# VectorE's second tile output one step later, and the mixing two steps later

## The chip, the cores and the metric

The kernel runs on one core of one Trainium2 chip. The metric is the device time of the whole program in microseconds, lower is better. The kernel before took 807.76 us in the median of three runs (805.2 to 822.42).

## The reference, cut to what matters

One gated cross-attention layer (grouped heads, softmax over 128 context rows) followed by a mixture of experts in which each of 32 x 128 = 4096 tokens goes to two of eight experts. Only the second half is touched here.

```
x  = x + tanh(g_xattn) * attention(layernorm(x), ctx, ctx)
z  = layernorm(x)
logits = tanh(z @ Wg1.T) @ Wg2.T;  two largest per token, softmax over these two
up   = z @ Wup[e].T + bup[e]            # 512 -> 256
h    = silu(up)
down = h @ Wdown[e].T + bdown[e]        # 256 -> 512
out  = x + tanh(g_ffn) * sum over the two chosen e of score * down
```

## The kernel before, in words

The program has two phases. In the first, 32 blocks of 128 tokens go through the attention; POOL scatters each normalized token twice into a table in DRAM that is sorted by expert ("slots"). In the second, 78 tiles of 128 rows of this table (49 for the first 21 blocks, 29 for the other 11) go through their expert, and each result tile is stored to DRAM ("expert_out"). When all 49 tiles of the first part are stored, POOL gathers the two result rows of each token of the first 21 blocks back, and these blocks are mixed with the residual while the other tiles still run. The last 11 blocks are gathered and mixed at the end.

The second phase is written out step by step (`tile_pipeline`, steps s = 0 to 81), each engine with its own `tile_step`, and a tile t passes through the steps t to t + 4:

- SP at step s: load tile s from the slots into `z_s` (L342; a ring of four buffers, the row comes from a table that is read first), then wait for `y_done` of tile s - 4 and store `y_sb` of it (L376), then, where blocks are mixed, store a mixed block (L390) and load the residual `r_in` of a later one (L363), which waits until an earlier block's store has landed.
- PE at step s: transpose tile s - 1 (L1105, called ft here), transpose the hidden tile s - 3 (L1112, ht), twelve matmuls of the first product of tile s - 2 (L1121 to L1123, up), six matmuls of the second product of tile s - 3 (L1134 to L1136, dn).
- ACT at step s: `hh` of tile s - 3 (L619), `zh` of tile s - 1 (L624), tanh of tile s - 2 (L629), and the scaling of a gathered tile `y2` (L634).
- VectorE at step s: `hl` of tile s - 3 (L886), `zl` of tile s - 1 (L892), u = up + bias of tile s - 2 (L901), then, when ACT's tanh of u is there, h = (tanh + 1) * u of tile s - 2 (L905), then y = 0.5 * dn + bias of tile s - 3 (L914). Behind these stand, in some steps, one piece of the tables of the second part or of the weights of the choices (`tables`, `weights_of_choices`), and in later steps the mixing (L927).

`hh` and `hl` are the high and the low part of the transposed hidden tile; dn needs both. `zh` and `zl` are the same for the transposed input tile, and up needs both. Mixing goes by a list written out ahead: block m of 21 is mixed in step MIX0 + m * (81 - MIX0) // 20, with MIX0 = 56. POOL's gathers do not go by that list: they wait for the stores of the 49 tiles and for free buffers (three of them).

Each engine works through its instructions in order, and a wait holds all that stand behind it on the same engine. SP is such a queue too: it is `sp.wait_ge(y_done, t + 1)` in its `tile_step` that stands between the load of one tile and the load of the next.

Of the kernel before, what the change touches and what calls it, by code (L numbers as in the profile page):

```python
# [19 lines left out]
ALU = mybir.AluOpType  # L20
# [4 lines left out]
B, S, D = 32, 128, 512  # L25
KV, G, HD = 8, 4, 16
H = KV * G
E, HE = 8, 256
# [8 lines left out]
NTILES = tuple(2 * n + E - 1 for _, n in SPLIT)  # L37
TILE0 = (0, NTILES[0])
TILES = sum(NTILES)
# [8 lines left out]
LOOP0 = 12  # L48
YRING = 3
RRING = 4  # L50
MIX0 = NTILES[0] + 7
RING = 4


def valid(b, n=B):

    return not isinstance(b, int) or 0 <= b < n


def wait(eng, sem, value):  # L60

    if not isinstance(value, int) or value > 0:
        eng.wait_ge(sem, value)
# [29 lines left out]
def mixed_at(s):  # L93

    return [m for m in range(NA) if isinstance(s, int) and MIX0 + m * (TILES + 3 - MIX0) // (NA - 1) == s]


def block_kernel(nc, x_d, ctx_d, gx_d, gf_d, wg1_d, wg2_d, w_d, bup_d, bdn_d, out_d):
# [5 lines left out]
    with top:  # L104
        def sb(name, shape, dt, stack=top):
            return stack.enter_context(nc.sbuf_tensor(name, shape, dt))

        def sem(name):
            return top.enter_context(nc.semaphore(name))
# [91 lines left out]
        bup = sb("bup", [P, E * HE], F32, p23)  # L201
        bdn = sb("bdn", [P, E * D], F32, p23)
# [10 lines left out]
        u_sb = [sb(f"u_sb{i}", [P, HE], F32, p2) for i in range(2)]  # L213
# [3 lines left out]
        y_sb = [sb(f"y_sb{i}", [P, D], F32, p2) for i in range(2)]  # L217
# [16 lines left out]
        bank = [s_ps[:, 0:512], s_ps[:, 512:1024], st_ps[:, 0:512], st_ps[:, 512:1024],  # L234
                bank_q[:, :], bank_a[:, :], bank_b[:, :], bank_c[:, :]]
# [29 lines left out]
        bup_loaded, bdn_loaded, scatter_over = sem("bup_loaded"), sem("bdn_loaded"), sem("scatter_over")  # L265
# [6 lines left out]
        ht_done, hh_done, hl_done, dn_done, y_done = (sem(n) for n in ("ht_done", "hh_done", "hl_done", "dn_done", "y_done"))  # L272
        y_stored = [sem(f"y_stored{i}") for i in range(2)]
# [12 lines left out]
        def expert_of(eng, t):  # L286

            return eng.value_load(tab_e[0:1, bass.ds(t, 1)], min_val=0, max_val=E - 1)
# [3 lines left out]
        def ring2(b, p, per=16):  # L292

            return (b - p) * (per // 2) + per
# [345 lines left out]
        def _(dve):  # L640
            v = nc.vector
# [99 lines left out]
            def weights_of_choices(n):  # L741

                if n == 0:
                    dve.wait_ge(exp2_done, 1)
                    then(v.tensor_scalar(coef[0][:, :], egap[:, :], 1.0, None, ALU.add))
                if n == 1:
                    then(v.reciprocal(coef[0][:, :], coef[0][:, :]))
                if n == 2:
                    dve.wait_ge(gate_ready, 1)
                    then(v.tensor_scalar(coef[0][:, :], coef[0][:, :], gates[:, 1:2], None, ALU.mult))  # L750
                if n == 3:
                    v.tensor_tensor(coef[1][:, :], coef[0][:, :], egap[:, :], ALU.mult).then_inc(coef_step, 1)
# [118 lines left out]
            dve.wait_ge(phase1_over, 4)  # L871
            dve.wait_ge(tab_done[0], 2)

            expert = [None, None]

            def tile_step(s, u, fresh):
                expert[1] = expert[0]
                if isinstance(s, int) and s - 2 == NTILES[0]:
                    dve.wait_ge(tab_done[1], 2)
                if valid(s - 2, TILES):  # L880
                    expert[0] = expert_of(dve, s - 2)
                t, p = s - 3, (u - 3) % 2
                if valid(t, TILES):
                    dve.wait_ge(hh_done, t + 1)
                    wait(dve, dn_done, t - 1)
                    v.tensor_tensor(hl[p][:, :], bank[4 + p][:, 0:HE], hh[p][:, :].bitcast(F32),  # L886
                                    ALU.subtract).then_inc(hl_done, 1)
                t, p = s - 1, (u - 1) % 2
                if valid(t, TILES):
                    dve.wait_ge(zh_done, t + 1)  # L890
                    wait(dve, up_done, t - 1)
                    v.tensor_tensor(zl[p][:, :], bank[p][:, :], zh[p][:, :].bitcast(F32),  # L892
                                    ALU.subtract).then_inc(zl_done, 1)
                t, p = s - 2, (u - 2) % 2
                if valid(t, TILES):
                    e = expert[0]
                    if isinstance(t, int) and t == 0:
                        dve.wait_ge(bup_loaded, 16)
                    dve.wait_ge(up_done, t + 1)
                    wait(dve, tanh_done, t - 1)  # L900
                    v.tensor_tensor(u_sb[p][:, :], bank[2 + p][:, 0:HE], bup[:, bass.ds(e * HE, HE)],  # L901
                                    ALU.add).then_inc(u_done, 1)
                    dve.wait_ge(tanh_done, t + 1)
                    wait(dve, ht_done, t - 1)
                    v.scalar_tensor_tensor(t_sb[p][:, :], t_sb[p][:, :], 1.0, u_sb[p][:, :], ALU.add,  # L905
                                           ALU.mult).then_inc(h_done, 1)
                t, p = s - 3, (u - 3) % 2
                if valid(t, TILES):
                    e = expert_of(dve, t) if fresh else expert[1]
                    if isinstance(t, int) and t == 0:  # L910
                        dve.wait_ge(bdn_loaded, 16)
                    dve.wait_ge(dn_done, t + 1)
                    wait(dve, y_stored[p], ring2(t - 2, p))
                    v.scalar_tensor_tensor(y_sb[p][:, :], bank[6 + p][:, :], 0.5, bdn[:, bass.ds(e * D, D)],  # L914
                                           ALU.mult, ALU.add).then_inc(y_done, 1)
                if s == 6:
                    tables(0, 15)
                if 8 <= s < 12:
                    weights_of_choices(s - 8)
                if 14 <= s < 30:  # L920
                    tables(1, s - 14)
                for m in mixed_at(s):
                    if m == 0:
                        dve.wait_ge(coef_step, 1)
                    dve.wait_ge(r_loaded[m % RRING], 16 * (m // RRING + 1))
                    dve.wait_ge(y1_loaded[m % YRING], 16 * (m // YRING + 1))
                    v.scalar_tensor_tensor(r_in[m % RRING][:, :], y1[m % YRING][:, :], coef[0][:, m:m + 1],  # L927
                                           r_in[m % RRING][:, :], ALU.mult, ALU.add).then_inc(mix1, 1)

            tile_pipeline(dve, tile_step)  # L930

            for i in range(NB):
# [240 lines left out]
```

## Time and profile before

| what | us |
|---|---|
| median of 3 runs | 807.76 |
| lowest, highest | 805.2, 822.42 |
| profiled execution | 814.38 |
| its span, first to last instruction | 812.5 |
| busy: PE, VectorE, ACT, POOL | 685.7, 562.3, 380.6, 293.3 |

The profile names the engines PE (matmul), PEld (TensorE's weight load), DVE (VectorE), ACT, POOL and SP; SPq is SP's queue of DMA issues. Times in rows of the trace are microseconds from the start of the span. In a row of the timeline, the first number is the start and the second the duration; in brackets stands how long the engine was idle before it and what ended that. A transfer's row is its issue, not its landing. Matmuls overlap each other, so a busy PE is not PE at its peak. The second phase reaches from about 456 us to the end; its tiles end at about 774 us.

### The profile page before, as it was taken

The page shows a single profiled execution, that of the slowest core. Times are in us where ns is not written, and L with a number is a line of the kernel's source. Part 1 is how long each engine was busy: PE and PEld are TensorE (multiplying, and loading weights), DVE is VectorE, ACT ScalarE, POOL GpSimd, SP SyncE. Part 2 cuts the span into 40 slices and gives each one's busy share as a digit, 9 for nine tenths or more (in the row PEclk, how much of TensorE's full clock was granted, in tenths as well). Part 3 has the DMA queues.
Part 4 walks back from the last instruction along what each step waited for, and adds up shares of the span by engine and source line. Part 5 has one row for each costly group of instructions (what it writes and reads, how often), then busy time and mean ns, then how long its engine had stood idle before and what let it go on. Part 6 is the DMA issues. An engine that isn't in the chain of part 4 may idle for free.

```text
span 812.5 us, 17880 instructions
## 1 busy us (share of the span) xinstructions
PE 685.7 (84%) x5232; PEld 463.7 (57%) x5232; DVE 562.3 (69%) x1541; ACT 380.6 (47%) x706; POOL 293.3 (36%) x406
## 2 busy tenths in 40 slices
PE   3788999999999999998898699989999979899700
PEld 2444544544445454554433588778999967677600
DVE  3567877877778777788863477666777747677635
ACT  2366666666666666666643133323333324344300
POOL 4123545445454454544433300000000026665465
PEclk9999999999999999999986599999999989999965
DMA  5532434434344343443221844444455458989898
GB/s 166 188 94 87 137 124 140 141 116 133 119 136 134 121 136 119 136 149 109 91 79 65 310 141 137 138 123 134 149 160 192 157 169 284 308 300 316 290 336 291
DMA packets 67847, 135.15 MB, mean 166 GB/s; under 512 B 8640, under 2 KB 12736, under 8 KB 67520
## 3 DMA queue, kind: packets, MB, share of 16 engines
q1 hardware_dynamic: 57088, 100.69, 37.9%
q0 software_dynamic: 10240, 33.56, 11.7%
q8 instruction: 37, 0.61, 0.3%
q14 instruction: 34, 0.28, 0.1%
q10 hardware_dynamic: 448, 0.02, 0.0%
HBM read 76.04 MB, written 58.20 MB: 165 GB/s over the span
## 4 chain that ended last, share of the span: by engine, by line
PE 62%; DVE 16%; issue 8%; DMA 4%; POOL 3%; SPq 2%; DVEq 1%; another core or an unknown queue 1%; ACT 1%; PEld 0%; POOLq 0%; PEldq 0%; ACTq 0%
PE s_ps L988 12%; DVE nmax L770 9%; PE bank_a L967 8%; PE st_ps L1011 7%; PE bank_c L1028 3%; DMA z_s<-slots 3%; PE st_ps L1121 3%; PE bank_b L976 3%; PE st_ps L1122 3%; PE st_ps L1123 3%; PE s_ps L1105 3%; POOL y_late L525 2%; PE st_ps L1019 2%; PE bank_c L1134 2%; PE bank_b L1134 2%
## 5 line engine op out<-in xcount | busy, mean ns | idle before, releaser
L770 DVE TENSOR_REDUCE nmax<-s_ps 128x8 f32<-128x1024 f32 x128 | 156.3, 1221 | 90.5 <-PE s_ps L988 85.3
L988 PE MATMUL s_ps<-k_t,q_t 32*128 32x256 f32 x1024 | 152.9, 417 | 39.0 <-DVE nmax L770 36.2
L556 ACT ACTIVATE probs<-st_ps 128x1024 f32<-128x1024 f32 x128 | 131.1, 1024 | 114.4 <-PE st_ps L1019 112.4
L1011 PE MATMUL st_ps<-q_t,k_t 32*128 32x512 f32 x512 | 147.9, 653 | 0.8 <-ACT probs L556 0.7
L988 PEld LDWEIGHTS s_ps<-k_t,q_t 32*128 32x128 f32 x1024 | 91.7, 192 | 89.5 <-DVE nmax L770 47.1
L504 POOL DMA_INDIRECT y<-expert_out,rows_all x42 | 40.4, 963 | 200.2 <-DMA expert_out<-y_sb 190.5
L1121 PE MATMUL st_ps<-w_hi,zh 128*128 x312 | 96.1, 308 | 0.7 <-DVE zl L892 0.7
L1122 PE MATMUL st_ps<-w_lo,zh 128*128 x312 | 89.0, 285 | 0.0
L1123 PE MATMUL st_ps<-w_hi,zl 128*128 x312 | 88.7, 284 | 0.0
L629 ACT ACTIVATE t_sb<-u_sb 128x256 f32<-128x256 f32 x78 | 32.6, 418 | 102.4 <-DVE u_sb L901 98.6
L967 PE MATMUL bank_a<-probs,v_aug 128*32 128x512 f32 x512 | 70.8, 624 | 0.0
L481 POOL DMA_INDIRECT slots<-z,slot_i x64 | 64.3, 1005 | 16.4 <-issue 16.1
L1121 PEld LDWEIGHTS st_ps<-w_hi,zh 128*128 128x128 f32 x312 | 60.8, 195 | 1.1 <-issue 1.1
L1122 PEld LDWEIGHTS st_ps<-w_lo,zh 128*128 128x128 f32 x312 | 61.0, 195 | 0.0
L1105 PE MATMUL s_ps<-ident_f,z_s 128*128 128x128 f32 x312 | 49.6, 284 | 13.2 <-DMA z_s<-slots 9.9
L1123 PEld LDWEIGHTS st_ps<-w_hi,zl 128*128 128x128 f32 x312 | 60.5, 194 | 0.0
L905 DVE SCALAR_TENSOR_TENSOR t_sb<-t_sb,u_sb 128x256 f32<-128x256 f32 x78 | 33.2, 426 | 37.8 <-ACT t_sb L629 36.3
L892 DVE TENSOR_TENSOR zl<-s_ps,zh 128x512 fp32r<-128x512 f32 x78 | 53.7, 688 | 5.2 <-ACT zh L624 2.2
L1105 PEld LDWEIGHTS s_ps<-ident_f,z_s 128*128 128x128 f32 x312 | 39.3, 146 | 27.3 <-DMA z_s<-slots 13.5
L472 POOL TENSOR_TENSOR x_res<-x_res,z 128x512 f32<-128x512 f32 x32 | 40.5, 1267 | 30.0 <-DVE z L663 30.0
L1019 PE MATMUL st_ps<-nm_t,pick 32*128 32x512 bf16 x256 | 50.6, 382 | 0.0
L624 ACT ACTIVATE zh<-s_ps 128x512 fp32r<-128x512 f32 x78 | 46.3, 593 | 1.2 <-PE s_ps L1105 0.9
(149 smaller groups left out, 1421.5 us busy)
## 6 DMA issues: line engine op xcount, KB each, us to landing
z_s<-slots SPq DMA_DIRECT2D x78, 256.0 KB
expert_out<-y_sb SPq DMA_DIRECT2D x78, 256.0 KB
x_in<-in_x SPq DMA_DIRECT2D x32, 256.0 KB, 2.6
wst<-in_w SPq DMA_DIRECT2D x32, 256.0 KB, 2.7
x_res<-in_x SPq DMA_DIRECT2D x32, 256.0 KB
x_scratch<-x_res SPq DMA_DIRECT2D x32, 256.0 KB, 2.0
r_in<-x_scratch SPq DMA_DIRECT2D x21, 256.0 KB, 5.6
out<-r_in SPq DMA_DIRECT2D x21, 256.0 KB
```

Source lines behind the costliest of these rows:

```text
L481: g.indirect_dma_start(out=slots_d[int(split_at(b7))], out_offset=bass.IndirectOffsetOnAxis(ap=slot_i[q7][:, j:j + 1], axis=0), in_=z[q7][ ...
L556: a.activation(out, st_ps[:, :].rearrange("t (k n) -> t k n", k=2), ACT.Exp, scale=HD ** -0.5).then_inc(exp_done[half], 1)
L770: v.tensor_reduce(out, s_ps[:, :].rearrange("s (r g c t) -> s r g c t", r=2, g=2, c=2), X_AXIS, ALU.max, negate=True).then_inc(max_done, 1)
L892: v.tensor_tensor(zl[p][:, :], bank[p][:, :], zh[p][:, :].bitcast(F32), ALU.subtract).then_inc(zl_done, 1)
L967: last = t_.matmul(bank_a[32 * j:32 * j + 32, :], v_aug[r][:, 32 * k:32 * k + 32], probs[:, k * G * S:(k + 1) * G * S], start=True, stop=True,
L988: last = t_.matmul(s_ps[:, HALF * rr + 2 * P * gg:HALF * rr + 2 * P * (gg + 1)], q_t[r2][row:row + ROWS32, P * g_:P * (g_ + 1)], k_t[r2][r ...
L1011: t_.matmul(st_ps[:, HALF * rr:HALF * (rr + 1)], k_t[r][row:row + ROWS32, P * i:P * (i + 1)], q_t[r][row:row + ROWS32, :], start=True, sto ...
L1019: last = t_.matmul(st_ps[:, HALF * rr:HALF * (rr + 1)], pick[i][row:row + ROWS32, :], nm_t[p][row:row + ROWS32, :], start=False, stop=True ...
L1105: last = t_.transpose(bank[p][:, P * c:P * c + P], z_s[r][:, P * c:P * c + P], ident_f[:, :])
L1121: t_.matmul(o, zh[p][:, P * c:P * c + P], w_hi[:, cols], start=(c == 0), stop=False)
L1122: t_.matmul(o, zh[p][:, P * c:P * c + P], w_lo[:, cols], start=False, stop=False)
L1123: last = t_.matmul(o, zl[p][:, P * c:P * c + P], w_hi[:, cols], start=False, stop=(c == DC - 1))
```

## The change

In VectorE's `tile_step`, y of tile s - 4 (instead of s - 3) is computed, and it stands between u and h of tile s - 2 instead of behind h. Its operands and waits are the same for a given tile. The expert number of a tile is kept for two steps longer. MIX0 becomes 58. SP's program is unchanged: it still stores y of tile s - 4 in step s, behind the load of tile s and ahead of the load of tile s + 1.

```diff
-MIX0 = NTILES[0] + 7
+MIX0 = NTILES[0] + 9
...
-            expert = [None, None]
+            expert = {}
 
             def tile_step(s, u, fresh):
...
                 if valid(s - 2, TILES):
-                    expert[0] = expert_of(dve, s - 2)
+                    expert[s - 2] = expert_of(dve, s - 2)
...
                     dve.wait_ge(up_done, t + 1)
                     wait(dve, tanh_done, t - 1)
-                    v.tensor_tensor(u_sb[p][:, :], bank[2 + p][:, 0:HE], bup[:, bass.ds(e * HE, HE)],
+                    v.tensor_tensor(u_sb[p][:, :], bank[2 + p][:, 0:HE], bup[:, bass.ds(expert[t] * HE, HE)],
                                     ALU.add).then_inc(u_done, 1)
+                t, p = s - 4, u % 2
+                if valid(t, TILES):
+                    if t == 0:
+                        dve.wait_ge(bdn_loaded, 16)
+                    dve.wait_ge(dn_done, t + 1)
+                    wait(dve, y_stored[p], ring2(t - 2, p))
+                    v.scalar_tensor_tensor(y_sb[p][:, :], bank[6 + p][:, :], 0.5, bdn[:, bass.ds(expert[t] * D, D)],
+                                           ALU.mult, ALU.add).then_inc(y_done, 1)
+                t, p = s - 2, (u - 2) % 2
+                if valid(t, TILES):
                     dve.wait_ge(tanh_done, t + 1)
                     wait(dve, ht_done, t - 1)
                     v.scalar_tensor_tensor(t_sb[p][:, :], t_sb[p][:, :], 1.0, u_sb[p][:, :], ALU.add,
                                            ALU.mult).then_inc(h_done, 1)
-                t, p = s - 3, (u - 3) % 2
-                if valid(t, TILES):
...
-                    dve.wait_ge(dn_done, t + 1)
-                    wait(dve, y_stored[p], ring2(t - 2, p))
-                    v.scalar_tensor_tensor(y_sb[p][:, :], bank[6 + p][:, :], 0.5, bdn[:, bass.ds(e * D, D)],
-                                           ALU.mult, ALU.add).then_inc(y_done, 1)
```

## Rows read from the trace of the kernel before

**Rows 1.** Busy time by stretch: engines' us (instructions), granted clock, DMA share, GB/s.

```profile
600.00:620.00 20.00, 20.00 (x143) 18.29 (x142) 15.11 (x30) 7.45 (x18) 0.00 (x0) 1.00 0.65 209
740.00:760.00 20.00, 16.57 (x112) 13.94 (x111) 13.79 (x28) 8.10 (x18) 12.73 (x12) 1.00 0.96 324
```

**Rows 2.** Timeline of one quiet step, without tables or mixing.

```profile
617.35 0.59 PEld L1105 LDWEIGHTS s_ps<-ident_f,z_s 128*128 128x128 f32 x4
617.41 0.43 DVE L905 SCALAR_TENSOR_TENSOR t_sb<-t_sb,u_sb 128x256 f32<-128x256 f32 x1 [0.48 <-ACT t_sb L629]
...
617.89 0.69 DVE L914 SCALAR_TENSOR_TENSOR y_sb<-bank_b,bdn 128x512 f32<-128x512 f32 x1
617.91 0.25 PEld L1112 LDWEIGHTS bank_a<-ident_f,t_sb 128*128 128x128 f32 x2
...
618.61 0.33 SPq L376 DMA_DIRECT2D expert_out<-y_sb  x1
...
619.67 0.34 SPq L342 DMA_DIRECT2D z_s<-slots  x1
619.95 0.42 DVE L901 TENSOR_TENSOR u_sb<-st_ps,bup 128x256 f32<-128x256 f32 x1
...
620.80 0.59 PEld L1105 LDWEIGHTS s_ps<-ident_f,z_s 128*128 128x128 f32 x4
```

**Rows 3.** Timeline of one step with a piece of the tables.

```profile
536.78 0.69 DVE L914 SCALAR_TENSOR_TENSOR y_sb<-bank_b,bdn 128x512 f32<-128x512 f32 x1 [0.22 <-PE bank_b L1136]
...
537.39 0.39 DVE L715 TENSOR_TENSOR pastw<-past,drop 128x232 f32<-128x232 f32 x1
...
538.53 0.42 DVE L886 TENSOR_TENSOR hl<-bank_a,hh 128x256 fp32r<-128x256 f32 x1 [0.75 <-DVE pastw L715]
...
539.20 0.50 PE L1134 MATMUL bank_c<-w_hi,hh 128*128 x1 [0.51 <-DVE hl L886]
...
539.47 0.42 DVE L901 TENSOR_TENSOR u_sb<-st_ps,bup 128x256 f32<-128x256 f32 x1
```

**Rows 4.** Timeline of PEld: starts of the 21 steps that hold the tables, first and last.

```profile
484.91 0.59 PEld L1105 LDWEIGHTS s_ps<-ident_f,z_s 128*128 128x128 f32 x4
...
568.90 0.59 PEld L1105 LDWEIGHTS s_ps<-ident_f,z_s 128*128 128x128 f32 x4
```

**Rows 5.** Timeline: first full step of the tiles, and ACT's longest wait, at the first gathers.

```profile
471.10 0.59 PEld L1105 LDWEIGHTS s_ps<-ident_f,z_s 128*128 128x128 f32 x4
...
658.02 0.38 ACT L619 ACTIVATE hh<-bank_a 128x256 fp32r<-128x256 f32 x1 [5.56 <-remote]
```

**Rows 6.** Timeline of PEld: starts of the 20 mixing steps, first and last.

```profile
673.66 0.59 PEld L1105 LDWEIGHTS s_ps<-ident_f,z_s 128*128 128x128 f32 x4
...
761.44 0.59 PEld L1105 LDWEIGHTS s_ps<-ident_f,z_s 128*128 128x128 f32 x4
```

**Rows 7.** Timeline of a stretch among them.

```profile
722.22 0.34 SPq L342 DMA_DIRECT2D z_s<-slots  x1
...
727.01 0.33 SPq L376 DMA_DIRECT2D expert_out<-y_sb  x1
...
727.71 0.42 PEld L1105 LDWEIGHTS s_ps<-ident_f,z_s 128*128 128x128 f32 x4 [2.01 <-DMA z_s<-slots]
...
730.14 0.42 DVE L901 TENSOR_TENSOR u_sb<-st_ps,bup 128x256 f32<-128x256 f32 x1
...
731.22 0.01 SPq L342 DMA_DIRECT2D z_s<-slots  x1
```

**Rows 8.** Loads of x_in (L306) from 100 to 400 us: issue to landing.

```profile
DMA to landing us min/median/max: 2.4/2.6/3.5
```

**Rows 9.** Loads of r_in (L363), all 21: issue to landing.

```profile
DMA to landing us min/median/max: 3.1/5.6/6.0
```

**Rows 10.** Groups of instructions, the mixing's line: busy us, mean ns, idle before.

```profile
L927 DVE SCALAR_TENSOR_TENSOR r_in<-y,coef,r_in 128x512 f32<-128x512 f32 x21 | 15.6, 743 | 0.0
```

**Rows 11.** DMA issues of the tile load; the other tile transfers have its shape.

```profile
z_s<-slots SPq DMA_DIRECT2D x78, 256.0 KB
```

More of the change, by code:

```diff
@@ L872, in _ @@
             dve.wait_ge(tab_done[0], 2)
-            expert = [None, None]
+            expert = {}
             def tile_step(s, u, fresh):
-                expert[1] = expert[0]
-                if isinstance(s, int) and s - 2 == NTILES[0]:
+                if s - 2 == NTILES[0]:
                     dve.wait_ge(tab_done[1], 2)
                 if valid(s - 2, TILES):
-                    expert[0] = expert_of(dve, s - 2)
+                    expert[s - 2] = expert_of(dve, s - 2)
                 t, p = s - 3, (u - 3) % 2
@@ L895, in tile_step @@
                 if valid(t, TILES):
-                    e = expert[0]
-                    if isinstance(t, int) and t == 0:
+                    if t == 0:
                         dve.wait_ge(bup_loaded, 16)
@@ L900, in tile_step @@
                     wait(dve, tanh_done, t - 1)
-                    v.tensor_tensor(u_sb[p][:, :], bank[2 + p][:, 0:HE], bup[:, bass.ds(e * HE, HE)],
+                    v.tensor_tensor(u_sb[p][:, :], bank[2 + p][:, 0:HE], bup[:, bass.ds(expert[t] * HE, HE)],
                                     ALU.add).then_inc(u_done, 1)
+                t, p = s - 4, u % 2
+                if valid(t, TILES):
+                    if t == 0:
+                        dve.wait_ge(bdn_loaded, 16)
[5 more added lines that the diff above has]
+                if valid(t, TILES):
                     dve.wait_ge(tanh_done, t + 1)
@@ L906, in tile_step @@
                                            ALU.mult).then_inc(h_done, 1)
-                t, p = s - 3, (u - 3) % 2
-                if valid(t, TILES):
-                    e = expert_of(dve, t) if fresh else expert[1]
-                    if isinstance(t, int) and t == 0:
-                        dve.wait_ge(bdn_loaded, 16)
-                    dve.wait_ge(dn_done, t + 1)
-                    wait(dve, y_stored[p], ring2(t - 2, p))
-                    v.scalar_tensor_tensor(y_sb[p][:, :], bank[6 + p][:, :], 0.5, bdn[:, bass.ds(e * D, D)],
-                                           ALU.mult, ALU.add).then_inc(y_done, 1)
                 if s == 6:
```

## The prediction, made before the changed kernel ran

> **What bounds the kernel now.** I read three views: busy time by stretch, to see where PE is full; the timeline of one step in each kind of stretch; the landing times of transfers. In the quiet stretch PE is busy all the time (20.00 of 20 us) and the DMA engines 65% [rows 1]. A step takes 3.45 us there, from one ft to the next, and nothing but PE's own work fills it [rows 2]. VectorE waits 0.48 us for tanh in it [rows 2]. Two other kinds of step are longer. The 21 steps that hold the tables take 83.99 us [rows 4] where 21 quiet ones would take 72.5 (21 x 3.45); 17 of them carry the 11.5 us, 0.68 each: y waits for the end of dn, the piece of table comes behind y, hl behind the table, and PE waits 0.51 us for hl [rows 3]. The 20 mixing steps take 87.78 us, 4.39 each [rows 6]; there PE waits for tile loads, 2.01 us in the one shown [rows 7], and the DMA engines are busy 96% at 324 GB/s [rows 1].
>
> **VectorE's part.** Nothing is added: the same instructions run in another order. The wait for tanh goes, since y takes 0.61 us where 0.48 were idle. In a quiet step this is a loss, because u to h is a chain through PE: h, then ht, then up, then the next u. Before: u, 0.46 to tanh, h 0.43; ht starts 0.07 after h's end (617.84 to 617.91), and the next u 2.04 after ht [rows 2]. After: u to y 0.47 (0.42 and the 0.05 that lies between h's end and y), y to h 0.61 (y to the next in [rows 3]), h 0.43, then 0.07 and 2.04: 3.62 us a step. The 2.04 holds a stretch in which PE waited for nothing, so this is an upper value, and 3.45 the lower.
>
> In a table step VectorE works without a pause: hl to u 0.94, table to hl 1.14 [rows 3], u to y 0.47, y to h 0.61, h to table 0.48: 3.64 us, against 4.13 before. That is the gain, 0.49 x 17 = 8.3 us at most.
>
> **SP's part.** y is not only computed later, its store is, and SP stands before that store with the next load behind it. Before: SP stored y 1.26 us into the step (618.61 against ft at 617.35), 0.03 after y's end, and issued the load 1.06 later, 2.32 us into the step [rows 2]. That load is for the ft two steps on, at 6.91: 4.59 us of lead. After: u starts 2.60 us into the step [rows 2], or 2.43 where ft had been waiting (727.71 to 730.14) [rows 7]; y starts 0.47 on, takes 0.69, the store follows in 0.03 and the load in 1.06: 4.68. So the lead falls to 2.2 us, and two steps take 4.68 plus the landing. No row has a landing of z_s in the quiet stretch; the same shape as x_in landed in 2.4 to 3.5, median 2.6 [rows 8], r_in in 3.1 at least [rows 9]. I take 2.6, the row nearest in traffic: 7.28 / 2 = 3.64 us a step. With 2.2 or less the load costs nothing; with 3.1 it makes 3.89.
>
> From the first full step at 471.10 [rows 5] to 673.66 [rows 6] are 53 steps and 202.6 us: 182.9 of quiet steps, 11.5 of tables, and 8.2 left, most of it at the first gathers, where ACT waits 5.56 us [rows 5]. After: 53 x 3.64 + 8.2 = 201.1, **1.5 us less**. Low end: 36 x 3.45 + 17 x 3.64 + 8.2 = 194.3 (8.3 less); high end: 53 x 3.89 + 8.2 = 214.4 (11.8 more).
>
> **The mixing steps.** Here the same lead is lost, and more stands in SP's queue between store and load: the store of a mixed block, the load of a residual, and its wait for an earlier store; together 4.21 us from store to load in [rows 7] (727.01 to 731.22), against 1.06 + 0.34 + 0.43 = 1.83 from issue times alone. The load took 5.49 to ft (722.22 to 727.71) [rows 7]. Before, VectorE stored y regardless of when the next tile came, so this cycle ran over three steps. After, y stands behind u, and u behind that tile: over two. Two steps take 2.43 + 0.47 + 0.69 + 0.03 = 3.62, plus 1.83 to 4.21, plus a landing of 3.1 to 5.5. I take 2.6, below the middle, since a longer step gives the blocks' stores more time to land, and 4.3, the middle: 10.5 / 2 = 5.26 us. Two of the 20 steps no longer mix. 2 x 3.64 + 18 x 5.26 = 102.0 against 87.8: **14.2 more**. Ends: 18 x 4.28 + 7.3 = 84.3 (3.5 less) but the bytes forbid less than 89, third rival; 18 x 6.66 + 7.3 = 127.2 (39 more).
>
> **Without a cost, and why.** The mixing two steps later gives nothing: VectorE never waited for a gathered block or a residual (idle 0.0 before 21) [rows 10]; the last mixing stays in the last step, so POOL's additions, ACT's scalings, and SP's issues of 21 blocks lie in 24 steps instead of 26. POOL's gathers wait for stores, not for this list; the first shifts with y of tile 48, inside the 8.2. Before h there now stands y's wait for dn (ended a step before) and for its buffer's store (issued two steps before); h, ht and PE stand behind it. Covered while a store lands within about 6.5 us (two steps less 0.7); beyond, all of it is paid. PE's dn needs y of two tiles before: about 2 us to spare. The last tile's y waits for the last dn as before, so the tail keeps its time.
>
> **Sum.** -1.5 + 14.2 = 12.7 us on 814.4, the profiled execution: 827.1. That one lies 6.6 us above the median of 807.76; on the median it is **820 us**.
>
> **Against a rule of the skill.** The trace shows the load 1.06 us behind the store in one queue [rows 2], so the store's semaphore times the load. The Trainium skill, "DMA: Bandwidth & Descriptors", section "Issuing engines are not separate DMA queues", says that DMAs from all engines run on the same 16 DMA engines and that issuing from several saves only the issuing time. By it the order in SP's queue hardly counts, and what counts is bytes: the third rival's time.
>
> **Rivals.** First, **tables win**: landings of 2.2 us or less in the quiet stretch, none of the 5.56 us wait at the gathers again, mixing steps unchanged. 8.3 less on the median of 807.8: 799; with the 8.2 gone too, 791. For it: the shortest x_in is 2.4 [rows 8]; against it: its median. Chance 0.14.
>
> Second, **the saturated cycle**, slower: in the mixing steps store to load stays at 3.0 (the middle) and the landing at 5.5, as the 96% suggests: 12.1 / 2 = 6.06 a step, 18 x 6.06 + 7.3 = 116.4, 28.6 more; 835 with the 1.5. It decides by itself from 5.36 us a step on, where the mixing costs 16 more. For it: r_in's median of 5.6 [rows 9]; against it: longer steps move fewer bytes a us. Chance 0.27.
>
> Third, **bytes alone**: the mixing stretch is bound by 16 full engines, and a load issued later meets a shorter queue. Per step 2 + 4 x 0.91 transfers of 256 KB [rows 11], 1.48 MB at 324 GB/s [rows 1]: 4.56 us, 18 x 4.56 + 7.3 = 89.4, 1.6 more, which the 1.5 cancels: 808. Chance 0.16.
>
> **How the numbers follow.** The forecast keeps 0.43. About 2% (16 us) is what a measurement of this kernel can tell from no change. Slower by more: the saturated cycle, and 0.4 of the forecast's chance, where mixing steps exceed 5.36: 0.27 + 0.17 = 0.44. Faster by more: the part of the first rival in which the gathers' wait goes too: 0.05. Within: 0.51. The forecast's own range is 812 to 830 (mixing steps of 4.8 to 5.8); the 8 in 10 range reaches from 801, inside the first rival, to 841, the second with quiet landings of 2.8.
>
> **What would show it.** The tanh wait gone from VectorE; quiet steps of 3.6 to 3.7 us with PE idle ahead of ft (a load that ends last) or of ht (h); table steps equal to them; SP's store about 3.7 us into the step; ft waiting for z_s in most mixing steps, at 5.3 us each, with DMA below 96%. Wrong if quiet steps stay at 3.45, if the lead of the loads does not shrink, or if y waits for its buffer's store.

## The result, and the profile after

The changed kernel takes 831.84 us (median of 10 runs, 818.85 to 843.11), the kernel before 807.98 beside it (10 runs, 803.62 to 822.42). The ratio is **1.0219 (95%: 1.0161 to 1.0276)**: slower, and whether by more than 2% the interval leaves open. It is not the quotient of the two medians, since it leaves out the longest executions of either kernel. 820 had been forecast; the time lies inside the range of 801 to 841. The profiled execution is one of the longer, 841.98 us with a span of 840.2, so its stages add up to more than the ratio gives.

Start with the stages, the timeline of PE's weight loads, at the starts of ft: of tile 4 (tiles are counted from 0, as in the program), of tile 57 (the first of the 20 steps that the forecast compared), of tile 59 (two steps later, as the list of mixing is), and of tile 77.

```profile
472.20 0.58 PEld L1104 LDWEIGHTS s_ps<-ident_f,z_s 128*128 128x128 f32 x4
...
687.52 0.43 PEld L1104 LDWEIGHTS s_ps<-ident_f,z_s 128*128 128x128 f32 x4 [1.10 <-DMA z_s<-slots]
...
696.37 0.42 PEld L1104 LDWEIGHTS s_ps<-ident_f,z_s 128*128 128x128 f32 x4 [2.14 <-DMA z_s<-slots]
...
785.03 0.52 PEld L1104 LDWEIGHTS s_ps<-ident_f,z_s 128*128 128x128 f32 x4
```

The 53 steps from tile 4 take 215.3 us against 202.6 [rows 5, 6], the next 20 steps 97.5 against 87.8 [rows 6], and what follows 55.2 (840.2 - 785.03) against 51.1 (812.5 - 761.44). With 1.1 in front of tile 4 this is 12.7 + 9.7 + 4.1 + 1.1 = 27.6, the difference of the spans within 0.1.

Now the waits of the changed kernel, a line for each that waits and what it waits for: us in all, times, the longest.

```profile
DVE hl L885 <- ACT hh L619: 98.9, 71, 3.2
...
PEld s_ps L1104 <- DMA z_s<-slots: 64.2, 53, 3.6
```

VectorE's wait for tanh, 0.48 us in the quiet step of [rows 2], has no line any more. In its place PE waits for tile loads, 64.2 us in 53 waits (before: 13.5 in 8), and VectorE for the ACT that stands behind PE. In the chain of waits the share of the tile loads rises from 2.9% to 11.7%. A quiet window of the changed kernel, with the columns of [rows 1]:

```profile
600.00:620.00 20.00, 17.68 (x120) 15.04 (x119) 11.95 (x25) 6.46 (x15) 0.00 (x0) 1.00 0.51 159
```

PE was full in the quiet window before; now 2.3 us of 20 are idle, and the DMA engines, at 51% instead of 65%, are not the reason: they wait for an issue. The timeline of some quiet steps of the changed kernel (start, us, engine, instruction) shows whose:

```profile
576.54 0.34 SPq L342 DMA_DIRECT2D z_s<-slots  x1
...
577.88 0.42 DVE L899 TENSOR_TENSOR u_sb<-st_ps,bup 128x256 f32<-128x256 f32 x1
...
578.22 0.68 DVE L907 SCALAR_TENSOR_TENSOR y_sb<-bank_c,bdn 128x512 f32<-128x512 f32 x1
...
578.82 0.41 DVE L913 SCALAR_TENSOR_TENSOR t_sb<-t_sb,u_sb 128x256 f32<-128x256 f32 x1
578.92 0.33 SPq L376 DMA_DIRECT2D expert_out<-y_sb  x1
580.00 0.34 SPq L342 DMA_DIRECT2D z_s<-slots  x1
580.18 0.42 PEld L1104 LDWEIGHTS s_ps<-ident_f,z_s 128*128 128x128 f32 x4 [1.49 <-DMA z_s<-slots]
...
583.49 0.59 PEld L1104 LDWEIGHTS s_ps<-ident_f,z_s 128*128 128x128 f32 x4
...
588.20 0.34 SPq L342 DMA_DIRECT2D z_s<-slots  x1
...
591.01 0.42 PEld L1104 LDWEIGHTS s_ps<-ident_f,z_s 128*128 128x128 f32 x4 [0.33 <-DMA z_s<-slots]
```

Read the order u, y, h on VectorE, then SP: the store 0.02 behind y's end, the load 1.08 behind the store. From ft at 583.49 to the load at 588.20 are 4.71 us, where 2.32 were before [rows 2]; ft follows that load by 2.81. The load at 576.54 took 3.64, and PE waited 1.49 us for it; which loads are late is the third question below.

### The profile page after: what moved, and what is told of

Its sections match the earlier page's. It is cut to its first block, busy times and chain, and to the rows that moved or that the text cites. A ratio compares the mean times of both kernels' runs of the same rounds, so it can differ in the third digit from the quotient of the medians.

```text
span 840.2 us, 17880 instructions
## 1 busy us (share of the span) xinstructions
PE 689.4 (82%) x5232; PEld 459.9 (55%) x5232; DVE 553.0 (66%) x1541; ACT 379.9 (45%) x706; POOL 293.0 (35%) x406
## 3 DMA queue, kind: packets, MB, share of 16 engines
q0 software_dynamic: 10240, 33.56, 11.7%
## 4 chain that ended last, share of the span: by engine, by line
PE 52%; DVE 14%; DMA 14%; issue 8%; SPq 6%; POOL 3%; ACT 1%; DVEq 1%; another core or an unknown queue 1%; POOLq 0%; ACTq 0%
PE s_ps L987 12%; DMA z_s<-slots 12%; DVE nmax L770 8%; PE bank_a L966 7%; PE st_ps L1010 7%; PE bank_c L1027 3%; PE s_ps L1104 3%; PE bank_b L975 3%; DVE y_sb L907 3%; SPq L340 3%; PE st_ps L1018 3%; POOL y_late L525 2%; PE st_ps L1120 2%; PE st_ps L1122 2%; PE st_ps L1121 2%
## 5 line engine op out<-in xcount | busy, mean ns | idle before, releaser
L1104 PE MATMUL s_ps<-ident_f,z_s 128*128 128x128 f32 x312 | 51.3, 289 | 43.5 <-DMA z_s<-slots 42.0
L1104 PEld LDWEIGHTS s_ps<-ident_f,z_s 128*128 128x128 f32 x312 | 35.9, 145 | 68.6 <-DMA z_s<-slots 64.2
L885 DVE TENSOR_TENSOR hl<-bank_a,hh 128x256 fp32r<-128x256 f32 x39 | 16.6, 424 | 68.5 <-ACT hh L619 63.9
L619 ACT ACTIVATE hh<-bank_a 128x256 fp32r<-128x256 f32 x39 | 15.0, 384 | 74.1 <-PE bank_a L1111 74.1
```

The source lines that it names most:

```text
L1104: last = t_.transpose(bank[p][:, P * c:P * c + P], z_s[r][:, P * c:P * c + P], ident_f[:, :])
```

## The experiments

Theory: the order on VectorE delays SP's store of y, the load behind it in SP's queue is late, and PE waits. Rivals: the mixing that begins two steps later is the cause; or the chain from u over h and PE to the next u is too long. Each ratio is against the kernel before, run on the same chip.

**The load one tile earlier, in the changed kernel.** SP loads tile s + 1 in step s; the ring of four holds it.

```diff
+LEAD = 1
...
-                t, r = s, u % RING
+                t, r = s + LEAD, (u + LEAD) % RING
```

> The changed kernel, but SP loads tile s + 1 instead of tile s in step s, so each load is issued ahead of the store that it stood behind. Theory (the later store of y delays the next load, two steps take 4.6 us plus a landing): the cycle now runs over three steps and no longer decides; steps without mixing fall from 4.06 us to 3.45 to 3.65, table steps to 3.65, mixing steps from 4.7 to about 4.5 (bytes); about 800 us, 0.99 of the kernel before. Rival A (the order on VectorE itself costs, u to h through PE, 3.62 us a step): quiet steps stay at 3.6 or more, PE waits ahead of ht, about 810 us. Rival B (late stores of y or the shorter list of mixing cost by themselves): stays near 825 us.

Measured: 800.79 us, **0.985 (0.9791 to 0.991)**. The steps that had grown from 3.46 to 4.00 us are at 3.47, those with tables at 3.53. PE is full again in the quiet window, as the busy times of this kernel show:

```profile
600.00:620.00 20.00, 20.00 (x138) 17.80 (x137) 13.75 (x29) 7.09 (x17) 0.00 (x0) 1.00 0.65 198
```

So all of the loss before the mixing was the late load. The order itself costs nothing there, and the chain through h does not bind: PE is full with the same order on VectorE.

**The mixing later, alone, in the kernel before.**

```diff
-MIX0 = NTILES[0] + 7
+MIX0 = NTILES[0] + 9
```

> The kernel before with MIX0 = 58 alone; VectorE's order as before. Theory: the mixing two steps later neither gains nor loses, since VectorE never waited for a gathered block and the last mixing stays in the last step: 805 to 811 us, ratio 1.00. Rival (the same 21 blocks in 24 instead of 26 steps crowd the transfers): mixing steps of 5 us, 815 to 820 us, ratio 1.01 or more.

Measured: 809.44 us, 0.9996 (0.9962 to 1.003). By itself it is worth nothing.

**The order alone**: the changed kernel with MIX0 as before.

```diff
-MIX0 = NTILES[0] + 9
+MIX0 = NTILES[0] + 7
```

> The changed kernel with MIX0 = 56 again: VectorE's order alone. Theory: the whole loss is the order's, with all loads behind the later store: 822 to 830 us, ratio 1.02, steps without mixing at 4.0 us, mixing steps at 4.6 to 4.8. Rival (the list of mixing is part of the loss): 812 to 818 us, ratio 1.01.

Measured: 832.63 us, 1.0168 (1.0092 to 1.0244). The interval overlaps that of the whole change: the order makes the loss. The sizes expected of the steps did not come: in this profile the 53 steps take 206.3 us and the next 20 105.6 (215.3 and 97.5 in the changed kernel). So the loss can fall in either stretch; why it moved was not tried.

**The load one tile earlier, in the kernel before**, the edit of the first experiment.

> The kernel before, with SP loading tile s + 1 in step s; VectorE's order and MIX0 as before. Theory: the quiet and the table steps keep their 3.45 and 4.13 us, since there the loads were early enough; PE's waits for tiles in the mixing steps fall from about 1 us a step, and these are then bound by bytes, 4.2 to 4.4 us each instead of 4.4: 803 to 808 us. Rival (loads are bound by the 16 engines' rate wherever they are issued): no change at all, 808 us, the same waits for z_s.

Measured: 802.15 us, 0.9895 (0.9843 to 0.9948). Its steps up to the mixing are those of the kernel before to the hundredth (3.46 quiet, 3.97 with tables, read from u to u over 20 steps of either kind), since 4.59 us of lead were enough there; its 20 mixing steps take 80.1 us instead of 87.8. In them the kernel before was bound by late loads too, not by bytes alone: the same 20 tiles go through in less time, with the DMA engines at 96% instead of 92%, as the windows of the 20 steps from ft to ft show, first of the kernel before, then of this one (the last but one number is the DMA engines' share):

```profile
673.66:761.44 87.78, 75.34 (x481) 63.85 (x480) 60.18 (x116) 35.51 (x77) 53.07 (x50) 0.98 0.92 311
```

```profile
669.83:749.80 79.97, 74.84 (x482) 63.23 (x481) 59.53 (x117) 35.65 (x77) 51.25 (x49) 1.00 0.96 331
```

**Both: the new order, the load one tile earlier, MIX0 as before.** The first experiment with MIX0 = NTILES[0] + 7.

> The changed order, SP loading tile s + 1 in step s, and MIX0 = 56 again. Theory (steps without mixing are PE's alone, the mixing is bound by bytes): 189 us from the third to the 56th u as with the load ahead and MIX0 = 58, and 80 to 84 us of mixing as in the kernel before with the load ahead: 794 to 800 us, ratio 0.98. Rival (with faster steps the gathers start too late for step 56, and VectorE waits for the first blocks): mixing 87 us, 800 us or more.

Measured: 789.56 us, **0.969 (0.9643 to 0.9738)**, faster. Against the kernel before with the same early load (0.9895) the new order now gains 2%: in the profiles the steps with tables go from 3.97 to 3.53 (20 of them, 8.8 us) and the ten steps around the first gathers from 42.6 to 38.3. Against the first experiment the mixing begins two steps earlier, and mixing and tail are 8.0 us shorter in the profiles (87.7 + 51.4 against 83.3 + 47.8). So the later mixing costs once the loads are on time, though it made no difference in the kernel before; why was not tried.

**The load two tiles earlier**, LEAD = 2, otherwise the same.

> As the one before, with SP loading tile s + 2 in step s. Theory (one tile of lead is enough outside the mixing, and there bytes bound): within 0.5% of the one before. Rival (lead is still short in the mixing steps): 3 to 5 us faster.

Measured: 788.32 us, 0.9694 (0.9636 to 0.9752). PE waits for no load at all any more (12.5 us in the one with one tile), and the ratio is the same. The profile is of the fastest of its six executions (782.86) and has 76.3 us for the 20 mixing steps, where the one with one tile has 83.3; so whether the last waits for loads cost anything is not shown. This and the one before are the best versions of all.

**What makes every fourth load late.** Up to the gathers every fourth load of the changed kernel takes 3.6 to 4.5 us, the others 2.6 to 2.9 where PE waits for them, but for two (tiles 17 and 18: 3.17 and 3.44). The trace shows a transfer of instructions (queue q8, one of 16 KB) in every fourth step. The DMA view of the late load at 480.67, from its issue to before its landing, and of the load of the same tile in the order-alone kernel, which was not late; queue, kind, packets, MB, share of the engines:

```profile
q1 hardware_dynamic: 235, 0.42, 54.2%
q8 instruction: 1, 0.02, 2.6%
```

```profile
q1 hardware_dynamic: 233, 0.41, 49.0%
q8 instruction: 1, 0.02, 2.1%
```

The same transfer is in both; what differs is when it starts. The starts of these transfers in the traces, for the loads of the tiles before the gathers (two that started at 3.17 and 3.68 us are left out, since PE did not wait for those loads):

| start after the load's issue | kernel, loads | landing (issue to ft) |
|---|---|---|
| 0.67 to 1.32 us | changed, 12 | 3.56 to 4.48 |
| 0.70 to 1.37 | PE's start moved (below), 12 | 3.37 to 4.03 |
| 0.77 to 1.91 | changed, again (below), 11 | 3.55 to 4.74 |
| 1.70 | waits on POOL (below), 1 | 4.40 |
| 2.32 | changed, again, 1 | 2.85 |
| 2.05 to 2.57 | waits on POOL, 10 | 2.60 to 2.78 |
| 2.05 to 3.01 | order alone, 11 | 2.53 to 2.81 in ten, 4.59 in one |

Three runs were made on it. The changed kernel again:

> The changed kernel once more, for a second profile. In the first, tile loads of the quiet stretch land in 2.6 to 2.9 us, but every fourth takes 3.6 to 4.5, and in each of these an instruction transfer of 16 KB starts 0.9 to 1.3 us after the load's issue; steps take 4.0 us. With the order alone the same instruction transfers start 2.1 us or later after the issue, no load is late, and steps take 3.65. Theory (a matter of phase, locked for one execution): this profile shows one of the two, with quiet steps of 3.65 or of 4.0 us, and which one goes with where the instruction transfers fall. Rival (another cause, fixed in the program): 4.0 again, with late loads that have no instruction transfer beside them, or none late with one.

Measured: 840.51 us median (822.02 to 845.52), with the pattern of the first profile.

The changed kernel with PE's program put off by 40 waits at its start:

```diff
-            pe.wait_ge(const_ready, 24)
+            for _ in range(40):
+                pe.wait_ge(const_ready, 24)
```

> The changed kernel with 40 more waits, all already fulfilled, ahead of PE's first: PE's program is moved by 40 instructions against its transfers of instructions, two thirds of a step (some 60 instructions a step). Theory: the transfers of 16 KB then start at another point of the step, away from 0.9 to 1.3 us after a load's issue; loads land in 2.6 to 2.9, quiet steps take 3.65 us, the whole 815 to 820 us. Rival (phase is not set by the program's place): as the changed kernel, quiet steps of 3.65 or 4.0 by chance, 820 to 840 us.

Measured: 836.81 us, 1.018 (1.0092 to 1.0268). PE's first matmul starts at 8.10 us instead of 6.80, so the waits ran, yet the transfers start where they did against the loads: 0.70 to 1.37 us behind them. A shift of PE's program by these 40 waits does not move them.

Then more instructions for POOL to fetch, in the changed kernel and in the one at 0.969: 64 waits on what is long done, in each of 42 steps.

```diff
             pool.wait_ge(rows_done, 1)
+            for t in range(6, 48):
+                pool.wait_ge(h_done, t)
+                for _ in range(64):
+                    pool.wait_ge(h_done, 1)
```

> The changed kernel with 64 more waits, all already fulfilled, on POOL in each step from 6 to 47, where POOL has no work: some 2,700 instructions more to be brought in, over the quiet and the table stretch alone. Theory (a transfer of instructions beside a tile load makes it late, and the late load is paid by PE since the lead is gone): more loads of 3.4 us or more, quiet steps of 4.2 us or more instead of 4.0, 5 to 15 us longer in this stretch. Rival (the instruction transfers only stand where PE waits anyway): quiet steps stay at 4.0 us.

> The same 2,700 waits on POOL in the kernel with the changed order, the load one tile ahead and MIX0 = 56. Theory: the loads have 3.5 us more, late ones are hidden, steps stay at 3.47 us, 787 to 793 us as without them. Rival (the waits or their transfers cost by themselves, apart from the loads): as much longer as the other kernel is.

Measured: 833.82 us, 1.0307 (1.0269 to 1.0346), and 818.12 us, 1.0122 (1.0073 to 1.0172). As a test of the loads both failed. The transfers of q8 stayed at 37; only another queue grew, from 34 to 45 transfers of 8 KB, as the list of queues of either shows:

```profile
q14 instruction: 45, 0.37, 0.1%
```

In the first of the two the q8 transfers came to start later, and its steps with tables take 3.70 us, not 4.02; the second has the steps of the version without the waits (3.53 and 3.47). The totals speak of something else: POOL was slower at its waits than the steps, and began its gathers at 675.70 and 672.91 us, where the kernel before does at 649.38 and the changed one at 666.44. In the second, whose like without the waits begins them at 635.84, the ten steps at the gathers grew from 38.3 to 66.5 us, and that is nearly all it lost. POOL's timeline at its first gather, in the one and the other:

```profile
675.70 0.98 POOL L508 DMA_INDIRECT y<-expert_out,rows_all  x1 [222.16 <-issue]
```

```profile
672.91 0.98 POOL L509 DMA_INDIRECT y<-expert_out,rows_all  x1 [219.87 <-issue]
```

So an early transfer goes with a late load in 36 loads of 36, and a later one with a load on time in 21 of 22. (Eleven further loads that PE waited for took 3.03 to 3.77 with no such transfer in them, eight of them of tiles 17 and 18; what made these late is open.) Nothing that was tried moved the transfer alone, but the traces show how it delays the load. A load lands in 16 parts, each with its own update of the semaphore. In all 36, fifteen parts had landed 2.47 to 3.02 us after the issue, about as in the other loads; only the last came later, 0.62 to 2.13 us behind the fifteenth, and always 1.35 to 1.70 us behind the end of the transfer, which took 0.91 to 1.85. The load issued at 576.54, whose last part landed 3.60 later, shows it: in a stretch ahead of that landing the DMA engines' share is 0.06, one of sixteen.

```profile
578.80:579.60 0.80, 0.32 (x2) 0.00 (x0) 0.43 (x2) 0.00 (x0) 0.00 (x0) 1.00 0.06 15
```

It is not PE's wait that makes these loads late: in the kernel before with the later mixing twelve loads have a last part at 3.23 to 3.81, each with a transfer from 0.76 ahead of its issue to 0.21 behind it, and PE waits for none of them, since the lead was still there. What sets the transfer's place against the loads stays open.

## Why the prediction was right, and where not

**SP's queue: right, in mechanism and in size.** The load was to be issued 4.68 us into the step; it is 4.71 in the steps shown. y follows u by 0.34 rather than 0.47 (577.88 to 578.22: it starts before the 0.42 of u are over), y to h 0.60 as said. Undoing only the delay of the load takes the loss away, and more.

**The skill's rule.** The kernels with and without the early load move the same bytes with the same instructions from the same engine, and differ in the place of one issue in SP's queue: 0.985 against 1.0219. The wait of the store is part of the load's delay. The third rival, by bytes alone, falls with it: over the 20 steps the DMA engines of the changed kernel are busy 84%, not full (687.52 to 785.03). The Trainium skill, "DMA: Bandwidth & Descriptors", section "Issuing engines are not separate DMA queues", holds that issuing from several engines saves only the time of issuing. No run here issues the tiles' transfers from several engines, and the section does not speak of a wait inside one queue; that the order in SP's queue would hardly count was the forecast's own step from it, and the two ratios decide against that step.

**The quiet steps: the landing was mis-sized.** "I take 2.6 ... 3.64 us a step": most loads landed in 2.6 to 2.9, but every fourth in 3.9 in the mean (twelve loads, 3.56 to 4.48). Two steps take the issue plus the landing, and PE cannot make up for a late ft in a step that it fills itself, so each late load puts off all that follows: 12 x (3.9 - 2.7) = 14.4. The forecast was 1.5 less for the 53 steps, the trace has 12.7 more: 14.2 between them. That the two agree so well is in part chance: with the same order, but one load late by such a transfer, the order-alone profile has 206.3 for the 53 steps, 9.0 less and not 13.2 (11 x 1.2). So the late loads are most of the miss, by 9 to 14 us, and the rest was not taken apart. The median of a shape's landings was the wrong size for a load that stands on the path; the long ones set the pace, and the row with 2.4 to 3.5 [rows 8] showed some. Before, a landing of 4.5 was still inside the 4.59 us of lead: the one late load there (issued at 616.96, 3.60) cost nothing.

**The upper value of 3.62 from u to h to u was no bound.** With early loads the steps of that order take 3.47, and PE is full. The term from u to h was too large: 0.47 + 0.61 = 1.08 in the forecast, 0.94 measured (577.88 to 578.82), and 0.91 before, from the u below to the h at 617.41 [rows 2]. So y fits into the wait for tanh.

```profile
616.50 0.42 DVE L901 TENSOR_TENSOR u_sb<-st_ps,bup 128x256 f32<-128x256 f32 x1
```

**The tables' gain was real, and hidden.** 8.3 had been worked out for them, 8.8 is what the new order gives once loads are early. In the changed kernel it goes into the wait for the load: those steps take 4.02 us against 3.97 before. The first rival's time (791 to 799 beside a median of 807.8) is what the changed kernel does with one more tile of lead: 0.985 of 807.8 is 796, its mixing steps unchanged as that rival had them (87.7 against 87.8).

**The mixing steps: the right cycle, its terms a little too long.** 18 steps take 88.7 us (696.37 to 785.03), 4.93 each, where 5.26 was forecast. From ft to the store are 3.48 in most (3.62 forecast). Over the loads of tiles 60 to 75 the store to the load is 1.07 to 3.78, 2.5 in the mean (2.6 taken), the load's issue to ft 2.7 to 6.0, 3.9 in the mean (4.3 taken), and in a few steps the load was not what came last. The two steps that no longer mix, which lie at the gathers, took 8.9 (687.52 to 696.37), not 7.3. Together 9.7 more instead of 14.2. In the order-alone profile the 20 steps take 5.28 each, so 4.93 is not the order's own number. The saturated cycle (6.06 a step) did not come: SP's wait for an older store was nearly gone (0.3 us in all, 7.7 before).

**Without a cost: right for the mixing's place** while the loads are not early, as the two runs that move only it show. The tail was to stay; it is 4.1 longer in this profile. Counted from the u of tile 76 the profiles of all these kernels range from 47.7 to 52.6, and the changed kernel's own second one has 50.5, so no cause is read from it.

So SP's queue as the cause was foreseen, the place of the loss was not: the forecast had all of it in the mixing and a gain in the 53 steps before. That the time came near is half luck: in the profile the 53 steps lost 14.2 more than forecast, the mixing 4.5 less, and 5.2 (the tail and the 1.1 in front of tile 4) were not forecast at all. Together that is 14.9 more than the 12.7 of the forecast, in an execution 10 us above the median; the ratio makes the loss 17.7 us on 807.8.

## What to carry to other kernels

Before a result is taken later on one engine, look at the queue that stores it: what stands behind that store is late by as much, even if it has nothing to do with it. Move the load ahead first, by as many steps as its ring holds, and then the order that saves the engine's time pays: here the order alone cost about 2%, and with the load one tile earlier it gained 2%. Where a load gets onto the path, cost it by its long landings and how often they come, not by the median.

## What was not expected of the hardware

Instruction transfers of 16 KB share the DMA engines with the tile loads. Where one started 0.7 to 1.9 us after a load's issue, the load landed in 3.4 to 4.7 us, held up by one of its 16 parts, which landed 1.35 to 1.70 us behind the end of the transfer; where the transfer started from 2.05 us on, in 2.5 to 2.9, but for one. Each of the five profiles kept to one of the two through nearly all its steps. Whether the wide spread of the changed kernel's executions, 24 us (818.85 to 843.11), comes from them was not shown. That of the kernel before is 19 (803.62 to 822.42); with the load one and two tiles earlier and the mixing as before it is 3 and 13 (788.09 to 791.42, 782.86 to 795.49), over six executions each.
